# Slot experts: three rounded products for the logits, and a round trip of x through memory

## The edit

The logits are made from rounded parts in fp32r: `y_hi * phi_hi + y_hi * phi_lo + y_lo * phi_hi`, where hi is the rounded value and lo is what remains. ScalarE rounds, VectorE subtracts. `y_hi` is laid over `x`, and `y_lo` over `y`; so `x` is stored to memory in the norm stage and read back at the start of H3. `phi_hi` and `phi_lo` take the two buffers of `phi`, and a raw quarter of `phi` is loaded to the staging buffer of the slots. The turning of `y` is in another order and shared between VectorE and ScalarE.

```diff
@@ slots_stage, H1 @@
+            PAIRS = [n for n in range(TURNS) if n % 4 < 2] + [n for n in range(TURNS) if n % 4 >= 2]
+            BLOCKS = [n for n in range(NBLK) if n % 2 == 0] + [n for n in range(NBLK) if n % 2]
+            def raw_phi(q):
+                return staged[:, 0] if q else phi[:, 1]
 SyncE
-                for q in range(2, Q):
-                    sp.wait_ge(s["logits_ps"], TB * (q - 1))
-                    sp.dma_start(phi[:, q % 2], t["H_phi"][q]).then_inc(phi_loaded[q % 2], 16)
-                    store(q - 2)
-                store(Q - 2)
+                for q in range(1, Q):
+                    if q > 1:
+                        sp.wait_ge(s["stored"], 16 * B * (q - 1))
+                    sp.dma_start(raw_phi(q), t["H_phi"][q]).then_inc(phi_loaded[1], 16)
+                    sp.wait_ge(s["staged_ready"], B * q)
+                    for b in range(B):
+                        sp.dma_start(slots_dram[b][:, :, (q - 1) * BLK:q * BLK], staged[:, b]).then_inc(s["stored"], 16)
 TensorE
                     if m == 0:
-                        pe.wait_ge(phi_loaded[q % 2], 16 * (q // 2 + 1))
+                        pe.wait_ge(s["phi_lo"], q + 1)
+                    if q == 0 and m % (TB // 2) == 0:
+                        pe.wait_ge(s["y_lo"], 2 + 2 * (m // (TB // 2)))
...
                     for b in range(B):
-                        for c in range(C):
-                            mm = pe.matmul(ps[:, 2 * (n % 2) + b, :], y[:, c, (b * TB + m) * P:(b * TB + m + 1) * P],
-                                           phi[:, q % 2, c, :], start=c == 0, stop=c == C - 1)
+                        tokens = slice((b * TB + m) * P, (b * TB + m + 1) * P)
+                        products = [(part[:, c, tokens], other[:, c, :]) for c in range(C)
+                                    for part, other in ((y_hi, phi_hi), (y_hi, phi_lo), (y_lo, phi_hi))]
+                        for k, (left, right) in enumerate(products):
+                            mm = pe.matmul(ps[:, 2 * (n % 2) + b, :], left, right, start=k == 0, stop=k == 3 * C - 1)
 ScalarE
+                round_phi(0)
+                act.wait_ge(x_kept, 16)
+                round_y(0)
+                round_y(1)
+                for i in range(4, TURNS):
+                    act.wait_ge(s["turned_ps"], i + 1)
+                    n = PAIRS[i]
+                    act.activation(y_tok[:, 2 * n:2 * n + 2, :], ps[:, 4 + i % 4, :].rearrange("p (k d) -> p k d", k=2),
+                                   ACT.Copy).then_inc(s["turned_too"], 1)
+                round_y(2)
+                round_y(3)
                 for n, (q, m) in enumerate(steps):
                     act.wait_ge(s["logits_ps"], n + 1)
+                    if m == TB - 1 and q + 1 < Q:
+                        round_phi(q + 1)
 VectorE
-                for n in range(TURNS):
+                for i in range(4):
...
+                rest_of_phi(0)
+                rest_of_y(0)
+                rest_of_y(1)
                 for n, (q, m) in enumerate(steps):
                     dve.wait_ge(s["logits_ps"], n + 1)
                     dve.tensor_copy(logits[:, TB + m, q * BLK:(q + 1) * BLK], ps[:, 2 * (n % 2) + 1, :]).then_inc(s["kept1"], 1)
+                    if m == TB - 1 and q + 1 < Q:
+                        rest_of_phi(q + 1)
...
+                    if n < 2:
+                        rest_of_y(2 + n)
@@ H3 @@
+                sp.dma_start(x[:, :, :], x_dram).then_inc(s["x_back"], 16)
...
                 def add(b):
                     dve.wait_ge(s["used"], HALVES * G * (b + 1))
+                    dve.wait_ge(s["x_back"], 16)
@@ program @@
-            norm_stage(nc, "nH", consts, norm_jobs(x, y), early=[(phi[:, n], t["H_phi"][n], phi_loaded[n]) for n in range(2)])
+            norm_stage(nc, "nH", consts, norm_jobs(x, y), early=[(phi[:, 1], t["H_phi"][0], phi_loaded[0]), (x_dram, x[:, :, :], x_kept)])
```

More of the change, by code:

```diff
@@ L68, in sem, with next_address @@
         return self.semaphores[-1]
+def next_address(nc):
+    return -(-nc.sbuf_base // 32) * 32
 def load_stage(nc, stage, pairs):
@@ L2203, in _, with slots_stage @@
             dve.wait_ge(s["x_added"], NBLK)
-def slots_stage(nc, consts, x, y, t, phi, phi_loaded, out):
+def slots_stage(nc, consts, x, y, t, phi, phi_loaded, x_dram, x_kept, out):
     N, PS = 64, 32
@@ L2242, in slots_stage @@
             ps = sc.psum()
-            names = "turned_ps turned logits_ps kept0 kept1 maximum max_ready diff_ready dispatch_ready slots_ps staged_ready stored"
+            names = """phi_hi phi_lo y_hi y_lo turned_ps turned turned_too logits_ps kept0 kept1 maximum max_ready
+                       diff_ready dispatch_ready slots_ps staged_ready stored"""
             s = {n: sc.sem(n) for n in names.split()}
@@ L2246, in slots_stage, with block_at @@
             TURNS = TILES // 2
+            PAIRS = [n for n in range(TURNS) if n % 4 < 2] + [n for n in range(TURNS) if n % 4 >= 2]
+            BLOCKS = [n for n in range(NBLK) if n % 2 == 0] + [n for n in range(NBLK) if n % 2]
             steps = [(q, m) for q in range(Q) for m in range(TB)]
+            y_hi, y_lo, phi_hi, phi_lo = (t[n] for n in ("soft_y_hi", "soft_y_lo", "soft_phi_hi", "soft_phi_lo"))
             block = stack.enter_context(nc.Block())
+            def block_at(n):
+                return slice(None), slice(None), slice(n * BLK, (n + 1) * BLK)
+            def raw_phi(q):
+                return staged[:, 0] if q else phi[:, 1]
             @block.sync
             def _(sp):
-                def store(q):
-                    sp.wait_ge(s["staged_ready"], B * (q + 1))
-                    for b in range(B):
-                        sp.dma_start(slots_dram[b][:, :, q * BLK:(q + 1) * BLK], staged[:, b]).then_inc(s["stored"], 16)
-                for q in range(2, Q):
-                    sp.wait_ge(s["logits_ps"], TB * (q - 1))
-                    sp.dma_start(phi[:, q % 2], t["H_phi"][q]).then_inc(phi_loaded[q % 2], 16)
-                    store(q - 2)
-                store(Q - 2)
+                for q in range(1, Q):
[3 more added lines that the diff above has]
+                    sp.wait_ge(s["staged_ready"], B * q)
+                    for b in range(B):
+                        sp.dma_start(slots_dram[b][:, :, (q - 1) * BLK:q * BLK], staged[:, b]).then_inc(s["stored"], 16)
                 sp.wait_ge(s["stored"], 16 * B * (Q - 1))
@@ L2266, in _, with turn @@
             def _(pe):
-                def turn(n):
-                    if n >= 4:
-                        pe.wait_ge(s["turned"], n - 3)
+                def turn(i):
+                    if i >= 4:
+                        pe.wait_ge(s["turned"], i - 3)
                     for k in range(2):
                         for c in range(C):
-                            tile = 2 * n + k
-                            mm = pe.transpose(ps[:, 4 + n % 4, k * D + c * P:k * D + (c + 1) * P],
+                            tile = 2 * PAIRS[i] + k
+                            mm = pe.transpose(ps[:, 4 + i % 4, k * D + c * P:k * D + (c + 1) * P],
                                               y[:, c, tile * P:(tile + 1) * P], consts["ident"][:, :])
@@ L2280, in gather @@
                     if n == 0:
-                        pe.wait_ge(s["turned"], TURNS)
+                        pe.wait_ge(s["turned_too"], TURNS - 4)
                     if m == 0 and q:
@@ L2288, in gather @@
                     mm.then_inc(s["slots_ps"], 1)
-                for n in range(TURNS):
-                    turn(n)
+                for i in range(TURNS):
+                    turn(i)
                 for n, (q, m) in enumerate(steps):
                     if m == 0:
-                        pe.wait_ge(phi_loaded[q % 2], 16 * (q // 2 + 1))
+                        pe.wait_ge(s["phi_lo"], q + 1)
+                    if q == 0 and m % (TB // 2) == 0:
+                        pe.wait_ge(s["y_lo"], 2 + 2 * (m // (TB // 2)))
                     if n >= 2:
@@ L2308, in _, with round_phi, round_y @@
             def _(act):
+                def round_phi(q):
+                    act.wait_ge(phi_loaded[min(q, 1)], 16 * max(q, 1))
+                    act.activation(phi_hi[:, :, :], raw_phi(q), ACT.Copy).then_inc(s["phi_hi"], 1)
+                def round_y(i):
+                    act.activation(y_hi[block_at(BLOCKS[i])], y[block_at(BLOCKS[i])], ACT.Copy).then_inc(s["y_hi"], 1)
+                round_phi(0)
[9 more added lines that the diff above has]
+                round_y(3)
                 for n, (q, m) in enumerate(steps):
                     act.wait_ge(s["logits_ps"], n + 1)
+                    if m == TB - 1 and q + 1 < Q:
+                        round_phi(q + 1)
                     act.activation(logits[:, m, q * BLK:(q + 1) * BLK], ps[:, 2 * (n % 2), :], ACT.Copy).then_inc(s["kept0"], 1)
@@ L2330, in stage_out, with rest_of_phi, rest_of_y @@
```

(34 more changed lines are left out.)

## The computation

```python
def _L3_ffn_ref(x, phi, W, b):
    logits = jnp.einsum('bmd,dnp->bmnp', x, phi)
    dispatch = jax.nn.softmax(logits, axis=0)
    bsz, m, n, p = logits.shape
    combine = jax.nn.softmax(logits.reshape(bsz, m, n * p), axis=-1).reshape(bsz, m, n, p)
    slots = jnp.einsum('bmd,bmnp->bnpd', x, dispatch)
    y = jnp.einsum('bnpd,nde->bnpe', slots, W) + b[None, :, None, :]
    out = jnp.einsum('bnpd,bmnp->bmd', y, combine)
    return out

x = x + _L3_ffn_ref(_layernorm(x, axis=-1), L3_ffn_phi, L3_ffn_W, L3_ffn_b)
```

## The kernel as it stood

| | |
|---|---|
| median of 3 runs | 3515.36 us |
| span of the profiled execution | 3514.0 us |
| PE busy in it | 2915.0 us (83%) |
| DVE / ACT / POOL busy | 2094.2 / 1432.1 / 1009.3 us |
| L2300, matmuls of the logits, x256 | 114.9 us |
| L2286, matmuls of the gathering, x256 | 115.2 us |
| norm stage nH | starts at 3095.95 us |
| first turning of y in H1 | starts at 3115.85 us |

### One profiled run, no edit

One profiled execution on the slowest core, in us unless ns is written; L12 is line 12 of the kernel. 1 busy time (PEld: TensorE's weight loads), 2 busy tenths in 40 slices (PEclk: granted clock), 3 DMA queues, 4 the chain that ended last, 5 costly groups with the idle time before them and its releaser, 6 DMA issues. The chain is left out here.

```text
span 3514.0 us, 42418 instructions
## 1 busy us (share of the span) xinstructions
PE 2915.0 (83%) x14688; PEld 1704.4 (49%) x14688; DVE 2094.2 (60%) x3775; ACT 1432.1 (41%) x2057; POOL 1009.3 (29%) x612
## 2 busy tenths in 40 slices
PE   6999999999998468869978799899879960089989
PEld 3555555555553353369942333333369940044457
DVE  4555565555551334567745688778567748843366
ACT  2444444444443334435624255454535630022264
POOL 2565565565565330036500000000026510001100
PEclk7999999999999778979979799999979975589999
DMA  1000000000002340035520000000035610001060
GB/s 34 5 7 1 6 6 0 6 6 0 6 2 48 119 136 10 27 137 217 192 67 1 13 4 3 4 5 1 4 136 216 216 62 5 5 15 36 24 240 25
DMA packets 73733, 179.78 MB, mean 51 GB/s; under 512 B 20315, under 2 KB 47963, under 8 KB 65640
## 3 DMA queue, kind: packets, MB, share of 16 engines
q0 software_dynamic: 19824, 112.37, 9.0%
q1 hardware_dynamic: 50824, 64.73, 6.0%
q10 hardware_dynamic: 2928, 0.63, 0.1%
HBM read 144.69 MB, written 31.48 MB: 50 GB/s over the span
## 5 line engine op out<-in xcount | busy, mean ns | idle before, releaser
L651 POOL TENSOR_TENSOR A_key_sums<-A_key_sums,A_probs 128x1024 f32<-128x1024 f32 (+1 forms) x224 | 527.2, 2373 | 227.2 <-ACT A_probs L552 227.2
L552 ACT ACTIVATE A_probs<-A_banks 128x512 f32<-128x512 f32 (+1 forms) x576 | 329.7, 597 | 385.0 <-PE A_banks L473 382.7
L601 DVE TENSOR_REDUCE A_part_max<-A_banks 128x1 f32<-128x367 f32 x768 | 354.0, 532 | 159.6 <-PE A_banks L394 158.2
L1959 DVE TENSOR_REDUCE F_part_max<-F_banks 128x1 f32<-128x512 f32 x512 | 324.7, 683 | 56.3 <-PE F_banks L1812 53.5
L1905 ACT ACTIVATE F_probs<-F_banks 128x1024 f32<-128x1024 f32 x256 | 248.9, 1022 | 249.8 <-PE F_banks L1858 249.7
L422 PE MATMUL A_banks<-A_probs,A_v_tok 128*64 128x512 f32 x1152 | 278.7, 605 | 0.0
L471 PE MATMUL A_banks<-A_q_one,A_k_one 128*128 128x512 f32 (+1 forms) x576 | 256.4, 445 | 25.0 <-ACT A_probs L552 21.9
L394 PE MATMUL A_banks<-A_k_one,A_q_one 128*128 128x368 f32 x768 | 229.9, 382 | 6.8 <-ACT A_v_tok L532 6.4
L473 PE MATMUL A_banks<-A_q_two,A_k_two 128*128 128x512 f32 (+1 forms) x576 | 227.8, 395 | 0.0
L853 POOL MEMSET F_ones_n<- 128x256 f32 x1 | 0.3, 312 | 730.5 <-POOLq L115 730.5
L394 PEld LDWEIGHTS A_banks<-A_k_one,A_q_one 128*128 128x128 f32 x768 | 147.1, 192 | 94.8 <-DVE A_part_max L601 58.6
(11 more groups left out here) (616 smaller groups left out, 6281.1 us busy)
## 6 DMA issues: line engine op xcount, KB each, us to landing
Hm_staged<-in_H_w SPq DMA_DIRECT2D x6, 1024.0 KB, 5.9
H_phi<-in_H_w SPq DMA_DIRECT2D x5, 1024.0 KB, 5.4
H_w<-in_H_w SPq DMA_DIRECT2D x5, 1024.0 KB, 6.9
moe_in_B<-A_zeros SPq DMA_DIRECT2D x1, 3855.0 KB
B_tile_in<-moe_in_B SPq DMA_DIRECT2D x15, 257.0 KB, 2.7
A_wqkv<-in_A_wqkv SPq DMA_DIRECT2D x8, 384.0 KB, 3.1
slots<-Hm_staged SPq DMA_DIRECT2D x6, 512.0 KB
g_x<-in_x SPq DMA_DIRECT2D x4, 512.0 KB, 5.7
```

The costliest lines, as they stand in the source:

```text
L552: act.activation(probs[0:kw, j, kt % RING, blk * BLK:(blk + 1) * BLK], ps[0:kw, half % 3, :], ACT.Exp, scale=1.0 / 8.0).then_inc(s["exp_re ...
L601: dve.tensor_reduce(part_max[:, i // 3, i % 3:i % 3 + 1], ps[:, MAX_BANKS[i % 3], 0:PIECE], AX.X, ALU.max).then_inc(s["piece_max"], 1)
L651: pool.tensor_tensor(key_sums[0:kw, j, :], before, probs[0:kw, j, kt % RING, :], ALU.add).then_inc(s["summed"], 1)
L1959: op = dve.tensor_reduce(part_max[:, maximum_at(hd, qt), kb:kb + 1], bank, AX.X, ALU.max)
```

## A guess before measuring

The prediction took TensorE to bound the block of logits and gathering, and summed 3515.4 - 23 (gain) + 4 (start) + 1 (changes of quarter) = 3497 us, 8 times in 10 between 3489 and 3508 us.

## On the chip

About level: a run takes 0.48% less time than it did.

The changed kernel takes 3494.58 us (median of 4 runs, 3492.35 to 3502.55); the kernel before, run beside it, 3513.99 us (3512.02 to 3522.15). The ratio is 0.9952, interval 0.9940 to 0.9964: 16.9 us less, between 12.7 and 21.1 us. (The two medians alone lie 19.4 us apart, inside that interval.) The forecast was 3497 us.

What follows compares the result with a forecast made beforehand.

Steps and rivals of the forecast that it cites:

- TensorE bounds the block: In the 32 steps of logits and gathering, TensorE takes 6.86 us a step without a gap; the other engines have room.
- The gain: In each step's logits, twelve fp32r matmuls take 2.71 us instead of 3.43 us; 23 us less over 32 steps.
- The cost at the start: First logits wait for VectorE's four copies and three subtractions: 3.2 us, up to 1 us more at the first sigmoids.
- The cost at changes of quarter: Rounding, subtracting and emptying the slots' banks mostly hide under TensorE's work; 1 us for all three changes together.
- The trip of x to memory and back is off the path: Storing x has the norm's twenty microseconds, reading back has half of the combining block; neither lies on the path.
- The sum: Whole kernel: 3515.4 us, less 23 us of gain, plus 4 us and 1 us of costs, gives 3497 us.
- The way to end slower: TensorE at half speed in all 32 steps, twelve products taking 5.4 us: about 3580 us; chance of ending slower 0.04.

## Review

### Why the prediction was right

The main cause: twelve matmuls of rounded operands (fp32r) take 2.74 us of TensorE where four fp32 ones took 3.43 us, in each of the 32 steps of logits and gathering (the block H1), whose length TensorE alone sets. A step went from 6.87 to 6.17 us, 22.4 us in all. With the rest of the change kept and one fp32 product put back, the block was as long as before (223.78 against 223.71 us) and the kernel 0.13% slower than before (interval 0.01 to 0.25%). With one of the three products left out the step fell again, by 0.906 us for four matmuls.

**TensorE bounds the block.** Held. The forecast read it from steps with no gap. After the change TensorE was busy for 50.00 of 50 us at full clock, and VectorE for 18.6 us.

**The gain, forecast as 23 us from 0.226 us a matmul.** Held: 0.228 us and 22.4 us. The price was read from the combining block of the kernel before, which has the same matmul with a weight load for each; there 176 took 39.8 us. The Trainium skill's page "TensorE: Matmul & The Clock Gate", section "Wait — 56ns, not 53.3ns?", gives a warm start-to-start distance of columns over 2.4 GHz and about 2.5 ns, 215.7 ns at 512 columns. The trace differs for fp32r with its weight loads, 228 ns; by the page's figure the estimate would have been 12 x 0.2157 = 2.59 us a step and 27 us in all. The measurement decides, and what the 12 ns are was not tried. The kernel before shows a matmul in fp32 as two rows 0.429 us apart, 0.858 us together. The Trainium skill's page "FP8 and Floating Point Precision", section "TensorE Precision Notes", counts four passes for true fp32; four distances of 215.7 ns, an estimate from the two pages, are 0.863 us, and the trace agrees with its 0.858 us. So three products against four passes is a gain of 20% on the logits and 10% on the step, not the 25% that counting alone gives.

**The cost at the start, forecast as 3.2 us and up to 1 us more.** Held: 3.00 us before the first logits, 0.7 us before the first gathering. The forecast added up the lengths of VectorE's work (four copies, three subtractions) to 7.1 us from the turning's start, against 6.70 us measured: four copies in a row took 2.4 us and three subtractions in a row 3.5 us, since each starts a little before the row of the one before ends. The trace of the kernel before had this already, eight copies of 0.68 us each in 4.9 us. With all eight copies of the turning on VectorE the first logits came 2.4 us later still, which shows that it is this chain.

**The cost at changes of quarter, part of the 1 us for all three.** Too high, harmlessly: no wait stands there, and the stretch of the 32 steps, 21.4 us shorter than before, is within 0.3 us of what the 22.4 us and the first gathering's wait of 0.7 us give. With only two products, 1.8 us of logits, the emptying of the banks in which the slots are gathered did show, 0.7 us each time. The margin was forecast rightly: 2.4 us hide under 2.74 us and not under 1.83 us.

**The trip of x to memory and back is off the path.** Held. Made twice it left the ratio where it was, 0.9956 against 0.9952, and a second reading back at 97% of the DMA engines left TensorE busy without a gap.

**The sum.** Forecast 18 us from start and block; measured 21.39 - 3.00 = 18.4 us. In part that is luck: the gain was put 0.7 us too high and the costs 1.0 us too high, and the two cancel. The other stretches added 1.2 us, for which the forecast had no term; 0.85 us of it is H2, the block of the experts. Its code is the same in all six traces (before, changed, four variants) and took 72.4 to 76.4 us. After its opening TensorE waited in it for 5.9 us in the kernel before, 6.7 us in the changed one and 9.0 us with the trip made twice: for the experts' weights, for the softmax, and once for something that the profile doesn't name. No edit touches this code and variants of the changed kernel differ by more than the 0.85 us, so it is not put down to the change; with one trace of each kernel this is argued and not shown.

**The way to end slower** was TensorE at half clock through the 32 steps, priced at about 3580 us. It didn't come: after the new wait of 2.8 us the clock was at 1.00, and it was 1.00 under the stream of fp32r matmuls. At the start it was nearer than it looked: in the trace with all eight copies on VectorE, TensorE came back from a wait of 5.2 us at half clock, for 3.4 us. The price was also too low. It doubled the logits alone, but the gathering would slow down with them: the rows of the norm's fp32 matmuls start 0.86 us apart at half clock and 0.43 us apart at full. A step would be 2 x 6.17 = 12.3 us instead of 6.87 us, by estimate 174 us more over 32 steps and about 3690 us in all.

### What to carry to other kernels

Where fp32 matmuls alone set a stage and there are rounded operands to be had, three fp32r products instead of one fp32 product saved a fifth of the time of those matmuls here; take the price of an fp32r matmul from a block of the same kernel that has it, with its weight loads, and count the preparation only where TensorE has to wait for it, at the start. Keep a new wait of TensorE short, by sharing the work ahead of it between engines: 2.4 us more of waiting cost another 1.5 us in the matmuls behind it, which began at half clock. Where the time ahead of the change varies by more than the effect (14 us between traces here, against an effect of 17 us), cut the traces at common instructions and compare the stretches.

### What the hardware showed that was not expected

- TensorE idle for 2.84 us came back at full clock, in four traces; idle for 5.23 us, in one trace, it came back at half clock, 1.2 GHz instead of 2.4 GHz. The granted clock was 0.56 over the first 3.7 us, with matmuls of 512 columns 0.42 to 0.43 us apart instead of 0.23 us in the first 3.1 us.
- The block of the 16 expert groups (H2), with the same code and about 290 GB/s of transfers, took 72.4, 72.6, 72.65, 73.5, 73.6 and 76.4 us in six traces. The longest had 276 GB/s, and TensorE waited longest in it, 9.0 us.
- An fp32r matmul right after fp32 ones is shown 0.79 us long, and starts 0.64 us ahead of the next, though the step's period leaves 0.228 us for it. The distance between two kinds of matmul is not the price of the first.
